# Reordering the last two chunks of a routing stage, with a residual addition split over two engines

### What is the reference?

```python
def _L0_ffn_ref(x, gate_w, w1, w2, w3, sw1, sw2, sw3, expert_bias):
    xt = x.reshape(bs * slen, dim)
    scores = jax.nn.sigmoid((xt @ gate_w.T).astype(jnp.float32))
    _, sel = jax.lax.top_k(scores + expert_bias[None, :], TOP_K)
    top_scores = jnp.take_along_axis(scores, sel, axis=1) * ROUTE_SCALE
    sel_flat = sel.reshape(-1)
    num_tokens_per_expert = jnp.zeros((E,), jnp.int32).at[sel_flat].add(1)
    order = jnp.argsort(sel_flat, stable=True)
    scores_sorted = top_scores.reshape(-1)[order].astype(x.dtype)
    tok_idx = order // TOP_K
    routed_in = xt[tok_idx] * scores_sorted[:, None]
    routed_out = _grouped_swiglu(routed_in, w1, w2, w3, num_tokens_per_expert)
    shared = jax.nn.silu(xt @ sw1.T) * (xt @ sw3.T) @ sw2.T
    out = shared.at[tok_idx].add(routed_out)
    return out.reshape(bs, slen, dim)
x = L0_attn_hidden_states
x = x + _layernorm(attn(_layernorm(x)))     # the attention, cut here
x = x + _layernorm(_L0_ffn_ref(_layernorm(x), ...))
```

### What does the change do?

PLAN and PE_LAST are rewritten from chunk 3's residual addition on. TensorE's list now takes chunk 3's transposes and gate behind chunk 2's second third, and chunk 2's last third behind chunk 3's logits. On ScalarE, chunk 3's sigmoid stands ahead of chunk 2's row copies ("xs"), and chunk 2's last SiLU behind them. The residual addition of chunk 3 is done half by VectorE (tiles 0 and 1) and half by GpSimd (tiles 2 and 3), with a new semaphore. The cast of chunk 3's transposed rows ("high half", the function last_high) becomes a unit of its own ahead of the positions. The high parts of chunk 2's thirds become units of their own on ScalarE; their low parts for the first two thirds stay on GpSimd under the name "pool low".

```diff
--- before.py
+++ after.py
@@ -254,18 +254,21 @@
         ("norm", 2, 3), ("norm", 2, 4), ("root", 2, 1), ("xs", 0, 1), ("route", 1), ("hid", 1, 1),
         ("norm", 2, 5), ("hid", 1, 2), ("proj", 3, 0), ("rank", 1), ("pos", 1), ("tr", 2, 0),
         ("tr", 2, 1), ("hilo", 2), ("xs", 1, 0), ("proj", 3, 1), ("gate", 2), ("norm", 3, 0),
-        ("root", 3, 0), ("norm", 3, 1), ("hid", 2, 0), ("logits", 2), ("x1", 3), ("norm", 3, 3),
-        ("norm", 3, 4), ("xs", 1, 1), ("root", 3, 1), ("norm", 3, 5), ("hid", 2, 1), ("route", 2),
-        ("hid", 2, 2), ("tr", 3, 0), ("tr", 3, 1), ("high", 2, 2), ("rank", 2), ("pos", 2),
-        ("xs", 2, 0), ("hilo", 3), ("gate", 3), ("xs", 2, 1), ("logits", 3), ("low", 2, 2),
-        ("route", 3), ("pos", 3), ("xs", 3, 0), ("xs", 3, 1), ("table",), ("hid", 3, 0), ("high", 3, 0),
+        ("root", 3, 0), ("norm", 3, 1), ("x1", 3),
+        ("hid", 2, 0), ("xs", 1, 1), ("high", 2, 0), ("norm", 3, 3), ("norm", 3, 4), ("root", 3, 1),
+        ("logits", 2), ("norm", 3, 5), ("hid", 2, 1), ("pool low", 2, 0), ("tr", 3, 0), ("tr", 3, 1),
+        ("route", 2), ("gate", 3), ("high", 2, 1), ("pool low", 2, 1), ("logits", 3), ("rank", 2),
+        ("pos", 2), ("xs", 2, 0), ("route", 3), ("xs", 2, 1), ("hid", 2, 2), ("high", 2, 2),
+        ("high half", 3), ("pos", 3), ("xs", 3, 0), ("hilo", 3), ("xs", 3, 1), ("low", 2, 2), ("table",),
+        ("hid", 3, 0), ("high", 3, 0),
         ("low", 3, 0), ("hid", 3, 1), ("high", 3, 1), ("low", 3, 1), ("hid", 3, 2),
         ("high", 3, 2), ("low", 3, 2), ("experts",)]
-PE_FROM = ("hid", 2, 2)
-PE_LAST = [("hid", 2, 2), ("tr", 3, 0), ("tr", 3, 1), ("rank", 2), ("gate", 3), ("logits", 3),
-           ("rank", 3), ("count",), ("hid", 3, 0), ("hid", 3, 1), ("hid", 3, 2)]
+PE_FROM = ("hid", 2, 0)
+PE_LAST = [("hid", 2, 0), ("logits", 2), ("hid", 2, 1), ("tr", 3, 0), ("tr", 3, 1), ("gate", 3),
+           ("rank", 2), ("logits", 3), ("hid", 2, 2), ("rank", 3), ("count",), ("hid", 3, 0),
+           ("hid", 3, 1), ("hid", 3, 2)]
 PE_PLAN = PLAN[:PLAN.index(PE_FROM)] + PE_LAST + PLAN[-1:]
-LATE = [u[1:] for u in PLAN if u[0] == "low"]
+LATE = [u[1:] for u in PLAN if u[0] in ("low", "pool low")]
 SEATED = [u for u in PE_PLAN if u[0] in ("tr", "proj", "gate", "logits", "hid", "rank", "count")]
 ROOTS = [(0, 0), (0, 1)] + [u[1:] for u in PLAN if u[0] == "root"]
 SEATS = 4
@@ -595,6 +598,7 @@
         c_std = sem("c_std")
         c_y1 = sem("c_y1")
         c_x1 = sem("c_x1")
+        c_x1_pool = sem("c_x1_pool")
         x1_stored = sem("x1_stored")
         c_xn = sem("c_xn")
         c_xhi = sem("c_xhi")
@@ -844,6 +848,8 @@
 
             def residual_out(n):
                 sp.wait_ge(c_x1, n + 1)
+                if n == CHUNKS - 1:
+                    sp.wait_ge(c_x1_pool, 1)
                 sp.dma_start(x1_d[n], x_c[:, :, :]).then_inc(x1_stored, 16)
 
             def residual_in(n):
@@ -1075,7 +1081,14 @@
                             out_offset=bass.IndirectOffsetOnAxis(place_c[:, c, k, t:t + 1], 0),
                             in_=rows_at(n), in_offset=None
                             ).then_inc(xs_late if n in LATE_ROWS else xs_out[n % RING], 16)
-                elif u[0] == "hid" and u[1:] not in LATE:
+                elif u == ("x1", CHUNKS - 1):
+                    c = CHUNKS - 1
+                    wait_alone(pool, c_x, 16 * (c + 1))
+                    wait_alone(pool, c_y1, c + 1)
+                    for t in range(2, TT):
+                        last = pool.tensor_tensor(x_c[:, t, :], y_c[c % 3][:, t, :], x_c[:, t, :], ALU.add)
+                    last.then_inc(c_x1_pool, 1)
+                elif u[0] == "pool low" or u[0] == "hid" and u[1:] not in LATE:
                     _, c, m = u
                     r = MROWS[m]
                     wait_alone(pool, c_ghi, c * MT + m + 1)
@@ -1532,12 +1545,14 @@
                 elif n == 2:
                     dve.wait_ge(c_x, 16 * (c + 1))
                     dve.wait_ge(c_y1, c + 1)
-                    for t in range(TT):
+                    for t in range(TT if c < CHUNKS - 1 else 2):
                         last = dve.tensor_tensor(x_c[:, t, :], y[:, t, :], x_c[:, t, :], ALU.add)
                     last.then_inc(c_x1, 1)
                 elif n == 3:
                     wait_alone(dve, c_x1, c + 1)
                     for t in range(TT):
+                        if t == 2 and c == CHUNKS - 1:
+                            dve.wait_ge(c_x1_pool, 1)
                         last = dve.bn_stats(st_c[:, t, :], x_c[:, t, :])
                     cc.post(last)
                 else:
@@ -1756,12 +1771,12 @@
                 elif u[0] == "x1":
                     norm(u[1], 2)
                 elif u[0] == "hilo":
-                    if u[1] == CHUNKS - 1:
-                        last_high()
                     for d in range(DC):
                         dve.wait_ge(c_xhi, DC * u[1] + d + 1)
                         dve.tensor_tensor(xT_lo[:, d, :], xT[:, d, :], xT_hi[:, d, :], ALU.subtract
                                           ).then_inc(c_xlo, 1)
+                elif u[0] == "high half":
+                    last_high()
                 elif u[0] == "route":
                     route(u[1])
                 elif u[0] == "pos":
```

### Where does the old version spend its time?

How to read it: one execution, slowest core, us unless ns; L and a number is a source line. 1 busy time by engine, 2 the same in 40 slices (tenths; PEclk the granted TensorE clock), 3 DMA queues, 4 the chain that set the end, 5 groups by cost and what they waited for, 6 DMA issues and landing times. The chain is left out here.

```text
span 803.6 us, 14124 instructions
## 1 busy us (share of the span) xinstructions
PE 745.3 (93%) x4450; PEld 475.9 (59%) x4450; DVE 471.5 (59%) x1169; ACT 381.0 (47%) x748; POOL 343.3 (43%) x439
## 2 busy tenths in 40 slices
PE   4999999989999999999989999899999599999996
PEld 3878787754555454555545444356656467777774
DVE  5634347765666666666666413648687734554376
ACT  4211212124666666666666655543567744444321
POOL 5700041364564756666655511104354533454432
PEclk9999999979999999999999999899999799999998
DMA  8854685671437598988996143162544437999385
GB/s 282 265 208 181 200 297 178 207 190 31 96 56 153 94 173 148 166 159 163 261 168 133 43 152 79 50 199 107 202 165 159 143 96 176 229 215 243 98 267 226
DMA packets 114534, 133.81 MB, mean 167 GB/s; under 512 B 58401, under 2 KB 75681, under 8 KB 113953
## 3 DMA queue, kind: packets, MB, share of 16 engines
q1 hardware_dynamic: 95664, 104.67, 49.0%
q0 software_dynamic: 16688, 21.84, 12.6%
q10 hardware_dynamic: 2112, 6.42, 2.6%
HBM read 84.59 MB, written 50.87 MB: 169 GB/s over the span
## 5 line engine op out<-in xcount | busy, mean ns | idle before, releaser
L1386 DVE CUSTOM_DVE_ANT_0 ps<-ps,alibi 128x1024 f32<-128x1024 f32 (+7 forms) x256 | 191.7, 777 | 106.9 <-PE ps L1802 80.3
L1166 ACT ACTIVATE probs<-ps,key_bias 128x512 f32<-128x512 f32 (+3 forms) x384 | 193.4, 583 | 122.0 <-PE ps L1880 109.7
L985 POOL TENSOR_SCALAR alibi<-rel_b,slp 128x256 f32<-128x256 f32 x128 | 116.8, 922 | 140.2 <-DVE xn_a L1359 71.0
L1906 PE MATMUL ps<-probs,ones 128*32 128x512 f32 (+3 forms) x768 | 146.4, 502 | 0.0
L1906 PE MATMUL ps<-probs,v_st 128*32 128x512 f32 (+3 forms) x672 | 127.2, 499 | 0.2 <-ACT raw L1186 0.2
L1802 PE MATMUL ps<-k_st,q_st 96*128 96x512 f32 (+3 forms) x288 | 95.7, 387 | 10.5 <-DVE rowmax L1386 8.7
L1802 PEld LDWEIGHTS ps<-k_st,q_st 96*128 96x128 f32 x288 | 47.6, 188 | 65.8 <-DVE rowmax L1386 48.6
L1880 PE MATMUL ps<-q_st,k_st 98*128 98x512 f32 (+3 forms) x288 | 78.8, 363 | 4.1 <-ACT probs L1166 3.5
L1009 POOL TENSOR_SCALAR_AFFINE_SELECT probs<-probs 128x256 f32<-128x256 f32 x112 | 45.1, 406 | 86.1 <-ACT probs L1166 84.3
L1091 POOL DMA_INDIRECT results_by_token<-ro,sent_t x46 | 45.6, 992 | 60.9 <-ACT ro L1281 33.1
L1906 PEld LDWEIGHTS ps<-probs,v_st 128*32 128x32 f32 x672 | 34.1, 110 | 59.8 <-issue 38.5
(11 more groups left out here) (194 smaller groups left out, 1313.7 us busy)
## 6 DMA issues: line engine op xcount, KB each, us to landing
qk_split<-qk_out SPq DMA_DIRECT2D x32, 512.0 KB, 3.7
q_st<-qk_split SPq DMA_DIRECT2D x36, 256.0 KB, 4.4
k_st<-qk_split SPq DMA_DIRECT2D x36, 256.0 KB, 6.5
w13r<-in_w POOLq DMA_DIRECT2D x16, 352.0 KB, 6.1
v_rows<-v_out SPq DMA_DIRECT2D x16, 256.0 KB, 2.0
attended<-raw SPq DMA_DIRECT2D x16, 256.0 KB, 3.7
att_c<-attended SPq DMA_DIRECT2D x4, 1024.0 KB, 7.3
rec_c<-one_over_sums SPq DMA_DIRECT2D x32, 128.0 KB, 4.6
```

Source lines behind the costliest of these rows:

```text
L985: pool.tensor_scalar(alibi[h % 2][:, cols], rel_b[:, cols], slp[:, it % GROUPS, h:h + 1], None, ALU.mult).then_inc(b_alibi, 1)
L1166: act.activation(probs[:, v % 4, e, 0:width], ps[:, score_bank(v, e), 0:width], ACT.Exp, bias=key_bias[it % 2][:, 2 * pair + e, j - 4 * qc ...
L1386: dve.tensor_tensor_reduce(scores, scores, alibi[h % 2][:, S - width:S], 1.0, -3e38, ALU.add, ALU.max, rowmax[:, h, i:i + 1]).then_inc(b_m ...
L1906: last = pe.matmul(ps[row:row + HD, VALUE_BANK, q0 - CH * qc:CH], lhsT, probs[:, v % 4, e, 0:width], start=j == 0, stop=j == 4 * qc + 3, t ...
```

### How long did it take before?

| what | value |
|---|---|
| median of 3 runs | 806.44 us (804.03 to 807.64) |
| the profiled execution's own time | 805.33 us |
| its span in the trace | 803.6 us |
| busy share of PE, DVE, ACT, POOL | 93%, 59%, 47%, 43% |
| last matmul of chunk 3's thirds (line 1787) | 659.29 us, took 0.39 us |
| residual addition of chunk 3, four tiles on DVE (line 1536) | 614.96 us, took 3.58 us |
| sigmoid of chunk 3 on ACT (line 1310) | 637.34 us, took 0.20 us |
| SiLU of one third on ACT (line 1218) | 0.60 us |
| product of one third on DVE (line 1668) | 0.69 us |
| four steps of the positions of chunk 3 on DVE (lines 1597 to 1605) | 640.37 to 641.28 us |
| a table load of ACT | 1.28 us |
| first expert matmul (line 2027) | 661.02 us |

### Faster or slower?

The kernel now needs 0.76% more time.

The changed kernel takes 812.65 us (median of 7 runs, 808.26 to 814.89) against 806.44 us (7 runs, 802.82 to 807.64): a ratio of 1.0076, 95% interval 1.0056 to 1.0096. It is slower by about 6 us, 0.76%.

What follows compares the result with a forecast made beforehand. TensorE was taken to bound the stage while it has work; transposes near 622, sigmoid 628.5 and the terms behind it put chunk 3's thirds at 642.1 against 640.76, 1.3 us later: 807.7 us, range 804.3 to 811.3.

Steps and rivals of the forecast that it cites:

- The moved third fits into TensorE's idle time ahead of chunk 3's rank, and a new wait opens behind it: TensorE: chunk 2's third unit, about 5.6 us, fills the hole before chunk 3's rank; afterwards TensorE idles again.
- Chunk 3's sigmoid to its thirds: ScalarE, then VectorE, from 628.5 to 642.1 us: copies 5.9, table load 1.28, SiLU, product, casts 1.44, positions 0.9, subtractions 2.49.
- Chunk 3's transposes to its sigmoid: Transposes start near 622 us, sigmoid at 628.5; before 11.3 us, with 5.9 of row copies that now stand behind it.
- Normalised rows of chunk 3 near 622 us: Chunk 3's normalised rows are ready near 622 us instead of 624.67, so its transposes start near 622.
- TensorE's clock low when chunk 3's thirds start: TensorE's clock should again be low at the start of chunk 3's thirds; no size given.
- VectorE and GpSimd adding at once as the strongest way to slower, 811 us: Chunk 3's residual addition: both engines hold each other up, every lost microsecond reaches the sigmoid, giving 811 us; slower 0.15.
- The row stores on GpSimd end no later than before: GpSimd's row stores were claimed to end no later than in the kernel before; no size given.

### Why was the prediction wrong?

Forecast were 807.7 us, 1.3 us more than before, in a range from 804.3 to 811.3. Measured were 812.65 us, 6.2 us more, a ratio of 1.0076 (1.0056 to 1.0096). Times "into the stage" count from chunk 2's first gate matmul, at 607.43 us in the trace before and 604.31 in the one after; the stage ends with the first matmul of chunk 3's thirds.

**The main cause** of the loss is that VectorE's casts and subtractions, which make the high and low parts of chunk 3's transposed rows, had to follow chunk 2's last third. These parts share their buffer with chunk 2's, and the change moved the last reader of chunk 2's parts, that third, behind chunk 3's logits on TensorE. Before, they ran beside chunk 3's gate and TensorE's wait for its result (629.73 to 633.57 us); after, they stand between two blocks of TensorE's work, and TensorE idles 6.73 us. With buffers of their own for chunk 3's parts, so that VectorE makes them during chunk 3's logits and the moved third, the stage fell from 38.9 to 32.0 us, and the kernel took 806.81 us against 805.29 before, a ratio of 1.0013 (0.9988 to 1.0037), no loss clear of the noise. With the third back ahead of chunk 3's transposes instead, and the casts behind chunk 2's positions, the stage was 32.4 us.

Not all of this is the buffer. The third's last matmul ended at 635.67 us, but the casts began only at 638.45, because VectorE's list has the third's product first, and that waited for its SiLU behind ScalarE's row copies; 0.8 us of positions stood between casts and subtractions. Casts and subtractions right behind the third would have ended near 639.6 instead of 643.10 us, an estimate from these rows (635.67, 1.4 and 2.5 us), with a stage of about 35.4 us, still 2 us longer than before. No run has the shared buffers and that order on VectorE.

Point by point:

- *The moved third fits into TensorE's idle time ahead of chunk 3's rank, and a new wait opens behind it.* Right: the chain of waits after the change shows both. The third took 7.07 us instead of 5.6, with its first matmuls at the low clock, but it ended ahead of the last row copy (635.91 us), so ScalarE still came last.
- *Chunk 3's sigmoid to its thirds.* Forecast 13.6 us: eight copies, table load, SiLU, product, casts, positions, subtractions. Measured 13.2 us, from 629.97 to 643.20. Right.
- *Chunk 3's transposes to its sigmoid.* Here the sum failed. It took the 11.3 us of before, subtracted all 5.9 us of row copies that no longer stood ahead of the sigmoid, and added 1.1, which makes 6.5 us; measured were 9.8 (620.16 to 629.97). The copies had not cost 5.9 us before, as the chain of waits and ScalarE's timeline of the kernel before show:

```profile
629.56 1.06 PE ps L2071 x8
630.63 2.62 issue
633.24 1.85 PE ps L2078 x8
```

```profile
632.57 0.58 ACT L1305 COPY logT_c<-ps 128x512 f32<-128x512 f32 x1
...
636.04 1.28 ACT L1310 ACT_TABLE_LOAD   x1
```

  Chunk 3's gate matmuls ran under the copies until 630.62 us and its logits until 635.09. Exposed were only the wait from 630.62 for the copy of the gate's result at 632.57, and the stretch from the end of the logits to the table load at 636.04: 1.95 + 0.95 = 2.9 us. So 3.0 us were credited that were never there to gain. The 1.1 us allowed for casts and table loads went elsewhere: the gate took 1.93 us instead of 1.06, and from the start of the transposes to the gate passed 3.92 us instead of 3.45. The sigmoid came 25.7 us into the stage instead of the 21.1 forecast.
- *Normalised rows of chunk 3 near 622 us.* That is 14.6 us into the stage; the transposes began 15.9 us into it, 1.3 us late. The four normalising operations of VectorE took 3.52 us instead of 1.92, with a subtraction of GpSimd inside them; with the residual addition on VectorE alone that subtraction fell elsewhere, and they took 1.91.
- *TensorE's clock low when chunk 3's thirds start.* Right, and more so than before: eleven matmuls of 0.63 us, against nine, stand ahead of those of 0.39.
- *VectorE and GpSimd adding at once as the strongest way to slower, 811 us.* The direction came true, not by this way: with the addition on VectorE alone the kernel still took 812.28 us, and the stage 37.8 us.
- *The row stores on GpSimd end no later than before.* Wrong. Chunk 2's places now wait for a rank that stands behind chunk 3's gate, and its copies for chunk 3's sigmoid. The first store of chunk 2 started 27.7 us into the stage instead of 23.9 (632.00 and 631.35 us in the two traces), and the first load of a sorted tile was issued 52.7 us into it instead of 47.2 (first fence before, second after, from SyncE's timeline):

```profile
654.61 1.36 SPq L891 DMA_TRANSPOSE xsT<-rows_by_expert  x1
```

```profile
657.00 1.36 SPq L897 DMA_TRANSPOSE xsT<-rows_by_expert  x1
```

  After the change TensorE's delay hid this. Where the stage was short again, with buffers of their own for chunk 3's parts or with the third back in its old place (808.88 us), the experts waited for these rows, and started 0.8 and 1.9 us later than before, counted from the start of the stage.

The sum of the stage: 1.3 us late at the transposes, 3.3 us from there to the sigmoid and 0.4 us won behind it make 4.2 us on top of the 1.3 us forecast, which is the 5.5 us measured. Up to the first expert it is 59.7 us against 53.6 before, 6.1 us later; the 0.6 us beyond the stage are chunk 3's thirds, with more matmuls at the low clock.

Not settled is how much ScalarE's copies ahead of the SiLU cost by themselves: with the SiLU between them the stage was 38.4 us, but the third itself ended 1.5 us later into the stage in that trace.

### What carries over to other kernels?

Work that is moved into a hole takes its buffers along: ask who must wait for the moved work's last read, and whether that writer had been hidden. When work is taken from ahead of a step, subtract only what of it was exposed, that is the waits that it ended and not its busy time (here 2.9 of 5.9 us); else what ran under it is counted as a gain. And a reorder that favours one chain delays another: look at the next limit (here the row stores) before the first is counted as won.

### What did the runs show of the hardware?

Sharing the residual addition of chunk 3 did not shorten it here. In the changed kernel with the addition on VectorE alone, its four tiles took 2.50 us (first fence, its timeline). Shared, as in the changed kernel, VectorE took 2.38 us for two and GpSimd 3.46 for its two, so the whole lasted from 609.92 to 613.46 us, 3.5 us (second and third fence, timelines of VectorE and GpSimd):

```profile
615.28 2.50 DVE L1540 TENSOR_TENSOR x_c<-y_c,x_c 128x512 f32<-128x512 f32 x4
```

```profile
609.92 2.38 DVE L1549 TENSOR_TENSOR x_c<-y_c,x_c 128x512 f32<-128x512 f32 x2
...
616.50 3.52 DVE L1517 TENSOR_SCALAR y_c<-x_c,mv_c,rstd_c 128x512 f32<-128x512 f32 x4
```

```profile
610.00 3.46 POOL L1089 TENSOR_TENSOR x_c<-y_c,x_c 128x512 f32<-128x512 f32 x2 [3.12 <-DVE y_c L1517]
...
618.46 1.27 POOL L1097 TENSOR_TENSOR g_lo<-g_c,g_hi 128x512 fp32r<-128x512 f32 x1
```

The four normalising operations' 3.52 us, against 1.92 before, have GpSimd's subtraction of 1.27 us inside them. With the addition on one engine that subtraction began at 621.23 us and met a VectorE operation on 4 elements a partition instead, which took 1.25 us instead of 0.17:

```profile
621.33 1.25 DVE L1501 TENSOR_SCALAR var_c<-mv_c 128x4 f32<-128x4 f32 x1
```

```profile
621.23 1.31 POOL L1088 TENSOR_TENSOR g_lo<-g_c,g_hi 128x512 fp32r<-128x512 f32 x1
```

The small operation ended with GpSimd's, at 622.6 us. The Trainium skill, "SBUF — State Buffer", section "Who interferes with whom", says that VectorE and GpSimd share a pair of ports, and that against a VectorE instruction in one of its modes with two ports, which this kind can enter, the engine that issues first holds the pair for its whole instruction while the other blocks. By that rule, if the small operation runs in such a mode, it waits for all that is left of GpSimd's, and the trace agrees, with 1.25 us against 1.31.

TensorE's granted clock over the stage was 0.86 before and 0.81 after the change. The transposes came after a wait of 2.6 us, and the gate, after one of 1.4 us, took 1.93 us instead of 1.06: nearly half the rate, so mostly at the lower of the two levels of 1.2 and 2.4 GHz. With the addition on VectorE alone the gate came after the same wait of 1.4 us and took 1.07 us, so that wait alone does not decide the level.
